# Recurrence kernel on one Trainium2 core: the turned memory reads move to PSUM banks 4 and 6

**Trace summary.** One profiled execution on the slowest core, in us unless ns is written; L12 is line 12 of the kernel. 1 busy time (PEld: TensorE's weight loads), 2 busy tenths in 40 slices (PEclk: granted clock), 3 DMA queues, 4 the chain that ended last, 5 costly groups with the idle time before them and its releaser, 6 DMA issues.

```text
span 2938.0 us, 50136 instructions
## 1 busy us (share of the span) xinstructions
PE 2532.6 (86%) x17636; PEld 1886.8 (64%) x17636; DVE 2005.3 (68%) x6442; ACT 1576.8 (54%) x2853; POOL 804.3 (27%) x891
## 2 busy tenths in 40 slices
PE   4988499999999444459999999999999999999998
PEld 2444143433334233347888888898888888888887
DVE  3222477777777348868888887676767676767675
ACT  1444277777777412236556555555555555555553
POOL 3666346531121165411111111111111111111111
PEclk9899699999999776679999999999999999999999
DMA  2444455543332264240111120101110102010100
GB/s 84 135 138 143 135 173 181 187 148 116 109 110 79 81 219 174 91 160 21 56 63 41 61 97 33 40 21 40 64 39 23 39 23 82 23 39 23 39 12 10
DMA packets 137540, 246.16 MB, mean 84 GB/s; under 512 B 23504, under 2 KB 96720, under 8 KB 132176
## 3 DMA queue, kind: packets, MB, share of 16 engines
q1 hardware_dynamic: 123344, 215.18, 22.4%
q0 software_dynamic: 13952, 27.82, 3.1%
HBM read 158.42 MB, written 84.49 MB: 83 GB/s over the span
## 4 chain that ended last, share of the span: by engine, by line
PE 45%; DVE 7%; ACT 3%; issue 2%; DMA 0%; SPq 0%; POOL 0%; DVEq 0%; POOLq 0%
PE ps L1441 10%; PE ps L1532 7%; PE ps L1515 6%; PE ps L1503 6%; PE ps L1427 5%; PE ps L1492 4%; PE ps L1474 2%; PE ps L1522 2%; PE ps L1483 2%; DVE m_delta L1766 1%; PE ps L1463 1%; ACT m_at L1634 1%; DVE m_mem L1775 1%; ACT m_kn L1622 1%; ACT m_eq L1614 0%
## 5 line engine op out<-in xcount | busy, mean ns | idle before, releaser
L786 DVE CUSTOM_DVE_ANT_0 a_masked<-ps,a_behind 128x128 bf16<-128x128 f32 (+3 forms) x1024 | 446.8, 488 | 140.6 <-PE ps L672 139.3
L1441 PE MATMUL ps<-m_xT,m_wqk 128*128 128x512 f32 x1536 | 420.6, 410 | 11.1 <-DVE m_own L1940 10.4
L758 ACT ACTIVATE a_p<-ps 128x1024 f32<-128x1024 f32 (+2 forms) x384 | 338.2, 882 | 150.6 <-PE ps L697 148.9
L1393 POOL TENSOR_TENSOR m_pr<-m_near,m_prec 128x512 f32<-128x512 f32 x128 | 133.8, 1046 | 805.3 <-DVE m_prec L1740 805.3
L1642 ACT ACTIVATE m_am<-ps,m_rd 64x128 f32<-64x128 f32 x896 | 263.2, 356 | 91.1 <-DVE m_rd L1761 88.5
L1441 PEld LDWEIGHTS ps<-m_xT,m_wqk 128*128 128x128 f32 x1536 | 270.9, 189 | 57.7 <-DVE m_own L1940 10.7
L672 PE MATMUL ps<-a_k,a_q 96*128 96x128 bf16 (+3 forms) x1024 | 233.2, 310 | 85.8 <-DVE a_rowmax L786 46.5
L1775 DVE TENSOR_TENSOR m_mem<-m_mem,ps 128x258 f32<-128x258 f32 x448 | 184.5, 423 | 124.2 <-PE ps L1515 118.4
L1515 PEld LDWEIGHTS ps<-m_delta,m_kn 128*128 128x128 f32 x1792 | 235.2, 190 | 40.9 <-DVE m_delta L1766 13.0
L1515 PE MATMUL ps<-m_delta,m_kn 128*128 128x129 f32 x1792 | 240.8, 276 | 16.8 <-ACT m_am L1642 12.7
L1503 PE MATMUL ps<-m_mem,m_sg 128*128 128x129 f32 x1792 | 239.7, 276 | 12.7 <-DVE m_mem L1775 12.5
(11 more groups left out here) (248 smaller groups left out, 4688.0 us busy)
## 6 DMA issues: line engine op xcount, KB each, us to landing
m_xT<-xt_dram SPq DMA_DIRECT2D x32, 1024.0 KB, 5.1
parts<-p_part SPq DMA_DIRECT2D x192, 128.0 KB
a_q<-parts SPq DMA_DIRECT2D x64, 192.0 KB
a_k<-parts SPq DMA_DIRECT2D x64, 192.0 KB
values<-p_v SPq DMA_DIRECT2D x16, 544.0 KB, 4.8
a_v<-values SPq DMA_DIRECT2D x64, 136.0 KB
outs<-a_o POOLq DMA_DIRECT2D x256, 34.0 KB
a_q<-parts SPq DMA_DIRECT2D x64, 128.0 KB
```

The costliest lines, as they stand in the source:

```text
L758: nc.scalar.activation(pt[u % 2][:, h0:h0 + n, START[k]:START[k + 1]], src, ACT.Exp, scale=float(HD) ** -0.5).then_inc(exp_done, 1)
L786: last = nc.vector.tensor_tensor_reduce(masked[:, to:to + wide], ps[:, 4 + at % 2, h * wide:(h + 1) * wide], behind[:, S - wide:S], 1.0, - ...
L1441: last = nc.tensor.matmul(ps[:, bank, :], weights, x, start=(c == 0 and n == 0), stop=(c == KC - 1 and n == 2))
```

**Starting point.**

| what | value |
|---|---|
| time, median of 3 runs | 2940.64 us (2938.78 to 2940.98) |
| the profiled execution | 2939.83 us, span 2938.0 us |
| TensorE matmul busy | 2532.6 us (86%) |
| VectorE busy | 2005.3 us (68%) |
| ScalarE busy | 1576.8 us (54%) |
| first and last start of `turn_read`'s transposes (L1522) | 1367.2 us and 2921.6 us |
| from 2000 to 2300 us: TensorE / VectorE / ScalarE busy | 295.02 / 211.06 / 169.40 us |
| from 1500 to 1700 us: TensorE / VectorE / ScalarE busy | 184.75 / 173.89 / 113.68 us |

**Task.**

```python
def step(carry, seg):
    mem, z = carry
    qq, kk, vv = seg
    sigma_q = jax.nn.elu(qq) + 1.0
    scores = jnp.einsum('bhsk,bhtk->bhst', qq, kk) / scale      # causal inside the segment
    att_dot = jax.nn.softmax(scores, axis=-1) @ vv
    att_mem = sigma_q @ mem / (sigma_q @ z)
    sigma_k = jax.nn.elu(kk) + 1.0
    delta = vv - sigma_k @ mem / (sigma_k @ z)
    mem_new = mem + jnp.einsum('bhsk,bhsv->bhkv', sigma_k, delta)
    z_new = z + sigma_k.sum(axis=-2, keepdims=True).transpose(0, 1, 3, 2)
    att = beta * att_mem + (1.0 - beta) * att_dot
    out = att.reshape(Bsz, SEG, H * DV) @ Wo
    return ((mem_new, z_new), out)
```

**Modification.** The turned reads go to banks 4 and 6. The wait on the keys' copy (`kn_ready`) is gone from both steps; the second read of each step waits for `sc_taken` instead. `score` of the first two heads waits for the additions of o. VectorE adds from the new banks.

```diff
@@ score(m, h)
                 if not (m.first and h == 0):
                     pe.wait_ge(sc_taken, m.upto(GH, h))
+                if h < 2 and m.i >= 2:
+                    pe.wait_ge(at_ready, Group(m.i - 2).upto(GH, 2 * h + 2))
@@ window(n, m, o) of TensorE
                     if o is not None and s in (0, 2):
                         if s == 0:
-                            if n is not None:
-                                pe.wait_ge(kn_ready, n.upto(GH, GH))
                             if not o.first:
                                 pe.wait_ge(acc_ready, o.upto(1, 0))
+                        elif m is not None:
+                            pe.wait_ge(v_ready, m.upto(NBLK, 2))
                         else:
-                            if m is not None:
-                                pe.wait_ge(v_ready, m.upto(NBLK, 2))
-                                pe.wait_ge(kn_ready, m.upto(GH, 1))
-                            else:
-                                pe.wait_ge(at_ready, o.upto(GH, 2))
-                        turn_read(o, s, 5)
-                        turn_read(o, s + 1, 4)
+                            pe.wait_ge(at_ready, o.upto(GH, 2))
+                        turn_read(o, s, 4)
+                        if s == 0:
+                            if n is not None:
+                                pe.wait_ge(sc_taken, n.upto(GH, GH))
+                        elif m is not None:
+                            pe.wait_ge(sc_taken, m.upto(GH, 1))
+                        turn_read(o, s + 1, 6)
@@ window(n, m, o) of VectorE
-                        add_read(o, s, 5)
-                        add_read(o, s + 1, 4)
+                        add_read(o, s, 4)
+                        add_read(o, s + 1, 6)
```

**After the run.** Change in run time: -1.0%.

| what | before | after |
|---|---|---|
| time, median of 5 runs each | 2940.98 us (2938.78 to 2945.22) | 2911.9 us (2908.67 to 2913.83) |
| ratio | | 0.9899, 95% interval 0.9885 to 0.9912 |
| the profiled execution | 2939.83 us, span 2938.0 us | 2908.67 us, span 2906.9 us |
| TensorE matmul busy | 2532.6 us | 2525.4 us |
| VectorE / ScalarE busy | 2005.3 / 1576.8 us | 2001.6 / 1576.8 us |

A forecast was written before the change was run, and what follows sets the result against it. TensorE, busy 295 of every 300 us, was taken to bound the recurrence after about 1780 us; 2940.6 - 22.5 (23 windows) - 1 (eight earlier windows) = about 2917 us, 8 times in 10 between 2911 and 2927.

The forecast's parts named there:

- The price of a window: At each window's start the first turned read starts 1.42 us after the turned keys instead of 0.44: 0.98 us back per window.
- Nothing behind the wait was to take the gain up: After the window's start, VectorE's memory update, idle 0.97 us for TensorE, moves up too; softmax's product is ready about 2 us ahead.
- The banks were said to be free in time: At the window's start, banks 4 and 6 are free before 2042.8, their last readers ending near 2041.3 and by 2041.92 us.
- this wait might show: In the eight earlier windows, the wait for the scores may show at step 2; no size of its own.
- The added waits in the scores: In the scores, the new waits ask for additions that the value projections already wait for, so they cost nothing.
- the term for the eight early windows: Same stall, but TensorE then waits for memory update or deltas instead: 1 us gained in all, between 3 lost and 6 gained.

**Why the prediction was right, and one term of it too small.**

The measured outcome is a gain of 29.1 us, from 2940.98 to 2911.9 us; 2917 us was forecast, with a range from 2911 to 2927 us. The main cause is the one forecast: once a window TensorE waited for ScalarE to copy the fourth head's turned keys out of PSUM bank 5, since the turned read wanted that bank. With the waits put back alone, the new banks kept, the kernel took 2941.2 us, ratio 0.9997 to the kernel before, and the wait showed 31 times for 25.9 us. With only the first of the two reads of a step moved off bank 5, the wait was still there but its idle time halved, from 0.83 to 0.39 us, and the kernel took 2929.12 us.

The forecast gain was 23.5 us. The two traces differ by 31.1 us, 2 us more than the medians, as the one of the changed kernel is of its fastest execution. Of the 7.6 us between forecast and traces, 5.7 us come from the eight early windows (6.7 for 1.0 us), 1.5 us from the late ones (24.0 for 22.5 us) and 0.4 us lie ahead of both.

- **The price of a window was forecast as 0.98 us**, the gap between turned keys and turned read (1.42 us) less that of a block that waits for nothing (0.44 us). That gap came back as 0.99 us, and the whole window is 1.10 us shorter (49.68 to 48.58 us), so this term was a little too small. The turned reads account for most of the rest: from the start of a pair to the next block it now takes 0.79 us and 0.80 us, where it took 0.85 us and 0.82 us. With half of the wait left, 0.39 us of idle time, the window stayed 0.62 us longer than with none. The gap carried more than the listed idle time of 0.83 us: in the trace of after, where nothing waits, the turned keys' row lasts 0.60 us and the next block starts 0.43 us after it began, so that the row's last 0.17 us lie behind that block; ahead of the stall in the trace of before nothing started in those 0.17 us. The profile models the ends of matmuls, so the 0.17 us is as good as that model; the 0.99 us is between starts and does not hang on it.
- **Nothing behind the wait was to take the gain up.** Right for windows 9 to 30: VectorE's 0.97 us of idle time ahead of the memory update closed to nothing without delaying TensorE, which is now busy 300.00 of 300 us from 2000 to 2300 us. In window 31, the last, which has no projections to fill the time, TensorE meets GpSimd's softmax product 1.13 us too early where it was 0.31 us too early before, and 1.0 us of the gain goes back.
- **The banks were said to be free in time.** Right from the second window on. In the first, TensorE waits 0.20 us at step 0 for VectorE to take the scores out of bank 6; at step 2, where the forecast thought that this wait might show, it never does. In the first window TensorE takes 1.27 us from the start of the turned reads to the next block, against 0.79 us in the others, and a wait for the scaled reads is 0.11 us longer; the window gained 0.38 us, and not 1.05 us. At the starts of windows 2 to 31 TensorE goes on into banks 4 and 6 without idling, where it idled 0.83 us each time for ScalarE's copy of the keys out of bank 5.
- **The added waits in the scores were said to cost nothing.** Right: with these waits alone taken out the period is 48.60 us, and 48.58 us with them.
- **The step that was off is the term for the eight early windows.** The forecast counted 1 us for all of them, because VectorE carries the feed-forward work there and TensorE "then waits for the memory update or deltas instead". They gained 6.7 us in the trace, more than even the 6 us that the forecast allowed as the most: about 1.05 us each but for windows 1 (0.38 us) and 7 (nothing). With the wait put back in them alone the kernel took 2917.61 us, 5.7 us more than with the change, and the other waits there were shorter by 0.2 us at most (12.1 us without it and 11.9 us with it for the scaled reads, 10.1 us both times for the memory update; none for the deltas is listed there). What the forecast took from averages over a long stretch (VectorE busy 173.89 of 200 us), the timeline of VectorE before at the start of an early window corrects:

```profile
1577.32 1.69 DVE L1847 TENSOR_TENSOR m_y<-m_y,m_xn 128x512 f32<-128x512 f32 x2
1580.12 0.42 DVE L1727 TENSOR_TENSOR m_near<-ps,m_mask 128x256 f32<-128x256 f32 x1 [1.11 <-PE ps L1474]
...
1583.47 1.66 DVE L1783 SCALAR_TENSOR_TENSOR m_at<-ps,m_share,m_at 128x256 f32<-128x256 f32 x4
1586.10 0.87 DVE L1775 TENSOR_TENSOR m_mem<-m_mem,ps 128x258 f32<-128x258 f32 x2 [0.97 <-PE ps L1515]
```

VectorE has finished its last piece of feed-forward work (L1847) and waits for TensorE twice, for 1.11 us ahead of the last scores and for 0.97 us ahead of the memory update. In a late window these are 2.88 and 0.97 us: there is less room before the window's start, and the same behind it. VectorE holds TensorE up at other steps of these windows, for 10.2 us in 15 waits for the memory update before and 10.1 us after. TensorE's wait at the window's start and VectorE's excess later lie one behind the other on one chain, so the two add up.

- **Window 7 alone gave all of its gain back**, at L1441, and for another reason: it waits for the next heads' weights. The DMA queue and TensorE, before and then after:

```profile
1688.10 0.44 SPq L1306 DMA_DIRECT2D m_wqk<-wqk_dram  x1
...
1692.07 2.33 PE L1441 MATMUL ps<-m_xT,m_wqk 128*128 128x512 f32 x9 [0.68 <-issue]
```

```profile
1682.02 0.44 SPq L1306 DMA_DIRECT2D m_wqk<-wqk_dram  x1
...
1685.99 2.34 PE L1441 MATMUL ps<-m_xT,m_wqk 128*128 128x512 f32 x9 [1.74 <-issue]
```

The load was issued at 1688.10 us before and at 1682.02 us after, and the projections started 3.97 us behind it both times, so TensorE's own earlier readiness was worth nothing there: its idle time rose from 0.68 to 1.74 us. In the traces of the four experiments this distance was 3.92 to 4.14 us, with idle times from 1.15 to 1.78 us. That it is the transfer which holds TensorE is read from this agreement, and no run moved the load by itself.

The parts add up: 0.4 us ahead of these windows, 6.7 us in windows 1 to 8, and 24.0 us from window 9 to the end make the 31.1 us between the traces, counted from the turned keys that end a window to the next ones. The granted clock is 1.00 from 1365 to 2880 us in the traces of before and after and of the four experiments, so no difference between them in that stretch comes from it.

**What to carry to other kernels.**

In this kernel a wait of under a microsecond between two blocks of the busiest engine cost more than its listed idle time, in every turn of the loop: 1.10 us with 0.83 us of idle time, 0.62 us with 0.39 us. So the gain to forecast is the difference between starts with and without the wait, and moving half of the second block took away a little less than half of the price. The wait went away once the second block wrote to a bank whose last reader had already ended. Before a gain is written off in a stretch where another engine looks full, look at that engine's idle times at the very place: if it too waits there for the engine that stalls, the stall adds to the chain, and removing it can be worth all of it, as it was here in six of eight such windows (about 1.05 us each). It was worth nothing in window 7, where TensorE's next projections started 3.97 us behind the issue of a load of weights with the wait and without it.

**What the runs showed of the hardware.**

- The 60 waits added ahead of the scores, all already met, cost TensorE nothing that can be seen: the window's period is 48.58 us with them and 48.60 us without them.
- The same eight transposes of a pair of turned reads take 1.09 us from first start to last end behind a wait that TensorE sat out, and 1.04 us in an unbroken stream. At step 2 they take 1.06 us (a few 1.07 us) wherever the wait for the keys' copy, already met, stands in front of the pair (in the old banks, and in the new ones with both waits put back), and 1.04 us wherever it does not, also with that wait between the two reads and the second read in bank 5. The next block starts 0.82 us and 0.79 to 0.80 us after the pair. So the 0.02 us go with this wait and not with the bank; why a met wait costs there what the 60 others did not was not tried.
- With the wait half filled by other work, the part of its price beyond the listed idle time stayed nearly the same: a window was longer by 0.27 us more than the idle time with 0.83 us of it, and by 0.23 us more with 0.39 us. Of the 0.27 us, 0.02 us are those of step 2.
